# Routing and dispatch of the first batch in slots of the last batch's attention

**Trace summary.** One profiled execution on the slowest core, in us unless ns is written; L12 is line 12 of the kernel. 1 busy time (PEld: TensorE's weight loads), 2 busy tenths in 40 slices (PEclk: granted clock), 3 DMA queues, 4 the chain that ended last, 5 costly groups with the idle time before them and its releaser, 6 DMA issues. The chain is left out here.

```text
span 1357.7 us, 22695 instructions
## 1 busy us (share of the span) xinstructions
PE 1036.5 (76%) x6216; PEld 752.1 (55%) x6216; DVE 841.2 (62%) x2345; ACT 731.0 (54%) x2199; POOL 417.4 (31%) x428
## 2 busy tenths in 40 slices
PE   5888889889888998898987647542527999878780
PEld 5646655677546775466745434331315777666660
DVE  3236875777867668677678458777203444456666
ACT  2146756656666565657767313332316777666670
POOL 1000120111111102111011222777754666555560
PEclk8799998899988999888978666776759999999995
DMA  9195436833357244481211087222238565666655
GB/s 220 43 316 185 145 114 210 276 97 127 98 192 261 90 126 125 142 280 50 78 48 47 9 253 248 103 106 104 107 116 291 155 181 175 205 211 190 194 167 187
DMA packets 158757, 212.84 MB, mean 157 GB/s; under 512 B 33566, under 2 KB 113061, under 8 KB 156610
## 3 DMA queue, kind: packets, MB, share of 16 engines
q1 hardware_dynamic: 140962, 174.94, 41.4%
q0 software_dynamic: 15392, 34.72, 7.0%
q10 hardware_dynamic: 2312, 2.10, 0.5%
HBM read 110.37 MB, written 109.66 MB: 162 GB/s over the span
## 5 line engine op out<-in xcount | busy, mean ns | idle before, releaser
L554 ACT ACTIVATE pr<-ps,negm 128x128 f32<-128x128 f32 (+3 forms) x512 | 266.1, 527 | 198.2 <-DVE negm L783 196.4
L783 DVE TENSOR_REDUCE negm<-ps 128x2 f32<-128x256 f32 (+3 forms) x256 | 209.2, 817 | 85.6 <-PE ps L971 84.5
L1314 POOL DMA_INDIRECT y_rows<-x2t x192 | 189.6, 988 | 129.4 <-issue 65.4
L969 PE MATMUL ps<-k,q 128*128 128x128 f32 (+3 forms) x512 | 183.0, 417 | 33.5 <-ACT pr L554 26.2
L432 POOL TENSOR_TENSOR ysq<-y 128x512 f32<-128x512 f32 (+1 forms) x20 | 20.7, 1037 | 579.7 <-DVE y L737 579.7
L1379 ACT COPY hsh<-wres 128x512 f32 x192 | 118.8, 619 | 64.4 <-issue 58.6
L792 DVE SCALAR_TENSOR_TENSOR pr<-pr,coef 128x128 f32<-128x128 f32 (+3 forms) x256 | 149.3, 584 | 2.3
L1303 POOL DMA_INDIRECT x_pages<-wres,slot x128 | 125.5, 981 | 63.6 <-issue 34.0
L969 PEld LDWEIGHTS ps<-k,q 128*128 128x128 f32 x512 | 107.5, 212 | 62.6 <-ACT pr L554 41.4
L1795 PE MATMUL ps<-hsh,hid 128*128 128x256 f32 x384 | 126.9, 413 | 17.7 <-DVE hid L1641 12.9
L544 ACT COPY att_t<-ps 128x128 f32<-128x128 f32 (+3 forms) x256 | 111.3, 435 | 35.0 <-PE ps L981 17.2
(11 more groups left out here) (269 smaller groups left out, 1772.5 us busy)
## 6 DMA issues: line engine op xcount, KB each, us to landing
x_pages<-empty_row SPq DMA_DIRECT2D x48, 544.0 KB, 4.7
x2t<-x_pages SPq DMA_DIRECT2D x192, 128.5 KB
head_scratch<-qs SPq DMA_DIRECT2D x32, 512.0 KB, 3.9
head_scratch<-ks SPq DMA_DIRECT2D x32, 512.0 KB, 4.3
q<-head_scratch SPq DMA_DIRECT2D x128, 128.0 KB, 2.7
k<-head_scratch SPq DMA_DIRECT2D x64, 256.0 KB, 3.3
xraw<-in_x_dram SPq DMA_DIRECT2D x4, 2048.0 KB, 10.4
wsh<-y_rows SPq DMA_DIRECT2D x6, 1024.0 KB, 5.4
```

The costliest lines, as they stand in the source:

```text
L554: e = nc.scalar.activation(pr[:, n % 2, m, po[i]:po[i] + nk], score_view(i)[:, m, :], ACT.Exp, bias=negm[:, n % 2, i, m:m + 1], accum_out= ...
L783: nc.vector.tensor_reduce(negm[:, n % 2, i, :], score_view(i), AX_X, ALU.max, negate=True).then_inc(max_sb, 1)
L969: nc.tensor.matmul(dst[:, m, :], q4[:, n % QB, m, P * i:P * (i + 1)], k4[:, n % QB, 0:nk], start=True, stop=False)
L1314: nc.gpsimd.indirect_dma_start(ys[:, :], bass.IndirectOffsetOnAxis(xg[:, u, IDW:IDW + 1].bitcast(U32), 0), y[:, i % WB, :], None, bounds_c ...
```

**Starting point.**

| | before |
|---|---|
| median of three runs | 1357.36 us |
| profiled execution, its own time | 1359.51 us |
| its span | 1357.7 us |
| TensorE busy, matmuls | 1036.5 us (76%) |
| VectorE busy | 841.2 us (62%) |
| ScalarE busy | 731.0 us (54%) |
| GpSimd busy | 417.4 us (31%) |

**Reference program.**

```python
h = tok(x)                       # relu(x W0^T) * (x W1^T), then Wo^T
h = concatenate([cls_tok, h])    # 513 tokens in a batch
h = h + attn(layernorm(h))       # softmax(q1 k1) - lam * softmax(q2 k2), causal, 16 heads
x2 = layernorm(h)
scores = sigmoid(x2 @ router_w.T)
sfc = scores + correction_bias   # 8 groups of 8 experts; the best 4 groups, in them the best 8 experts
tidx = top_k(where(group_kept, sfc, 0), 8)
tw = scores[tidx] / (sum(scores[tidx]) + 1e-20) * 2.5
routed = sum over e of combine[:, e] * (relu(x2 @ up_w[e]) ** 2 @ down_w[e])
out = h + routed + relu(x2 @ shared_up_w) ** 2 @ shared_down_w
```

**Patch.** Of batch 0 (4 of the 17 row tiles) the sum, the normalisation, the logits, the routing up to its slots, the copies and the 32 scatters leave the second block and run in slots 0 to 50 of the last batch's attention, on the same engines. For that, tiles of the token network and projections of the first block share memory with the tiles of the second, and the two copy buffers (three before) lie in spare memory and in the values of a batch that is done. The transposed rows of batch 0 are kept in DRAM and read back.

In the second block the batches 1 to 3 are routed first. The weights of the chosen experts (`weigh`) and the shared expert of all batches come behind that on VectorE and TensorE; on ScalarE each batch's shared expert stands at a fixed place among the copies. The experts that load late lie at the other end of their memory. The functions `choose`, `count`, `pages`, `place`, `weigh`, `weights` hold the operations of before, some of them cut into stages.

```diff
+    STAGED = 1
...
+    XB = 2
...
+    def scatter(pool, t, js):
+        pool.wait_ge(id_sb, t + 1)
+        pool.wait_ge(xc_sb, 2 * t + 2)
+        pool.wait_ge(slot_sb, group_of[t] + 1)
+        for j in js:
+            nc.gpsimd.indirect_dma_start(
+                xs[:, :], bass.IndirectOffsetOnAxis(slot[:, t, j:j + 1].bitcast(U32), 0),
+                xc[t % XB][:, j, :], None).then_inc(xc_out[t % XB], 16)
+
+    def copies(act, t, part_):
+        m, js = rows[t], slice(TOPK // 2 * part_, TOPK // 2 * (part_ + 1))
+        if t >= XB:
+            act.wait_ge(xc_out[t % XB], 16 * TOPK * (t // XB))
+        act.wait_ge(nmr_sb, t + 1)
+        nc.scalar.activation(xc[t % XB][0:m, js, 0:D], acc[0:m, t, :].unsqueeze(1).to_broadcast([m, TOPK // 2, D]),
+                             ACT.Identity, bias=nmr[0:m, t:t + 1], scale=rrs[0:m, t:t + 1]).then_inc(xc_sb, 1)
...
+        v_second = sb("v_second", [P, NR * H * VD])
+        v = [over(NR, H * VD), v_second[:, :].rearrange("p (r n) -> p r n", r=NR)]
+        xc[1] = v_second[:, 0:TOPK * XW].rearrange("p (j n) -> p j n", j=TOPK)
...
+        LAST = SLOTS * (B - 1)
+        FIRST_LOAD = LAST - 20
+        sum_at = (LAST, LAST + 7)
+        scale_at = (LAST + 4, LAST + 11)
+        norm2_at = (LAST + 5, LAST + 12)
+        turn_slots = ((6, 7, 9, 12), (27, 28, 29, 30))
+        logit_at = (LAST + 13, LAST + 31)
+        keep_at = (LAST + 15, LAST + 33)
+        choose_at = (LAST + 14, LAST + 34)
+        rank_at = (LAST + 26, LAST + 44)
+        pages_at = ((LAST + 29, LAST + 31), (LAST + 47, LAST + 48))
+        place_at = ((LAST + 32, LAST + 33), (LAST + 49, LAST + 50))
+        weights_at = (LAST + 23, LAST + 45)
+        copy_at, scatter_at = LAST + 30, LAST + 35
+        piece_at[LAST + 4] = ("rwt", 0, 0)
...
+                if sl == FIRST_LOAD:
+                    sp.wait_ge(x_ps, DC * B)
+                    sp.wait_ge(h_out, 16 * NR * STAGED)
+                    sp.wait_ge(o_out, 16 * NR * STAGED)
+                    for g in range(STAGED):
+                        a, z = groups[g]
+                        sp.dma_start(acc[:, a:z, :], h_dram[g * T:g * T + S, :].rearrange("(t p) d -> p t d", p=P)
+                                     ).then_inc(h2_in[g], 16)
+                        sp.dma_start(o_first(g), o_dram[g * T:g * T + S, :].rearrange("(t p) d -> p t d", p=P)
+                                     ).then_inc(h2_in[g], 16)
...
+                if sl in keep_at[0:STAGED]:
+                    g = keep_at.index(sl)
+                    sp.wait_ge(x2t_sb, XT * (g + 1))
+                    sp.dma_start(x2_dram[g], x2_first[g]).then_inc(small_in, 16)
...
+                t, k = divmod(sl - scatter_at, TOPK // 2)
+                if 0 <= t < XT * STAGED:
+                    if k == 0:
+                        tag(pool, t)
+                    scatter(pool, t, range(2 * k, 2 * k + 2))
...
+                t, k = divmod(sl - copy_at, TOPK // 2)
+                if 0 <= t < XT * STAGED and k < 2:
+                    if t < XB:
+                        act.wait_ge(pool_c2, POOL_C2)
+                    copies(act, t, k)
...
+            def staged(kind, g, k):
+
+                t = XT * g + k
+                if kind == "sum":
+                    dve.wait_ge(clear_sb, 3)
+                    dve.wait_ge(h2_in[g], 2 * 16)
+                    add_rows(dve, t, o_first(g)[:, k, :])
+                    row_stats(dve, t)
+                    row_moments(dve, t)
+                elif kind == "norm":
+                    row_norm(dve, g, XT * g + 2 * k)
+                    row_norm(dve, g, XT * g + 2 * k + 1)
+                elif kind == "choose":
+                    choose(dve, g, k)
+                elif kind == "count":
+                    count(dve, g)
+                elif kind == "weights":
+                    weights(dve, g)
+                elif kind == "pages":
+                    dve.wait_ge(rk_sb, g + 1)
+                    pages(dve, g, rk[:, XT * NX:GT * NX], k)
+                elif kind == "place":
+                    place(dve, g, rk[:, 0:XT * NX].rearrange("p (t e) -> p t e", e=NX), k)
...
-            for g in range(B + 1):
+            for g in range(STAGED, B + 1):
                 for t in range(*groups[g]):
                     turned(t)
-                if g < 2:
+                if g < B - 1:
                     sigmoid(g)
-            for g in range(B + 1):
-                a, z = groups[g]
-                copies(a)
+            sigmoid(B - 1)
+            first = XT * STAGED
+            act.wait_ge(sum_sb, NT)
+            for t in range(first, NT - 1):
+                copies(act, t, 0)
+                copies(act, t, 1)
+                if t == first + 1:
+                    for g in range(STAGED):
+                        shared(g)
+                elif t % XT == XT - 1 and t < NT - 2:
+                    shared(t // XT)
+            nc.scalar.activation(xc_tail[:, :, 0:D], acc[0:B, NT - 1, :].unsqueeze(1).to_broadcast([B, TOPK, D]),
+                                 ACT.Identity, bias=nmr[0:B, NT - 1:NT], scale=rrs[0:B, NT - 1:NT]).then_inc(xc_sb, 1)
+            for g in (B - 1, B):
                 shared(g)
-                if g + 2 < B:
-                    sigmoid(g + 2)
-                for t in range(a + 1, z):
-                    copies(t)
...
+            for g in range(STAGED, NG2):
+                for k in range(8):
+                    choose(dve, g, k)
+                count(dve, g)
+                dve.wait_ge(fill_ps, g + 1)
+                for k in range(2):
+                    pages(dve, g, ps[:, BT, 0:NX], k)
+                dve.wait_ge(rank_ps, g + 1)
+                for k in range(2):
+                    place(dve, g, ps[:, BR, 0:(routed[g][1] - routed[g][0]) * NX].rearrange("p (t e) -> p t e", e=NX), k)
+                weights(dve, g)
+            dve.wait_ge(pool_c2, POOL_C2 + 3)
+            for k in range(2):
+                last = nc.vector.tensor_scalar(ended, ends[0:PAGES // 2, :, :].rearrange("p g e -> p (g e)"),
+                                               page_no[:, k:k + 1], 0.0, ALU.is_le, ALU.add, accum_out=e_col[:, k:k + 1])
+                if k == 0:
+                    link(dve, last)
+            last.then_inc(ecol_sb, 1)
             for g in range(NG2):
-                choose(g)
-                count(g)
-                if g:
-                    add_shared(g - 1)
-                pages(g)
-                place(g)
-                weigh(g)
-                if g == NG2 - 1:
-                    for k in range(2):
-                        last = nc.vector.tensor_scalar(ended[:, :], ends[0:PAGES // 2, :, :].rearrange("p g e -> p (g e)"),
-                                                       page_no[:, k:k + 1], 0.0, ALU.is_le, ALU.add,
-                                                       accum_out=e_col[:, k:k + 1])
-                        if k == 0:
-                            link(last)
-                    last.then_inc(ecol_sb, 1)
+                add_shared(g)
+                weigh(dve, g)
+            add_shared(NG2)
             dve.wait_ge(table_ps, 1)
-            link(nc.vector.tensor_copy(e_all[:, :], ps[0:1, BT, 0:PAGES]))
-            nc.vector.tensor_scalar(table[:, :], e_all[:, :], NX - 1, None, ALU.bitwise_and).then_inc(table_sb, 1)
-            for g in (NG2 - 1, NG2):
-                add_shared(g)
+            link(dve, nc.vector.tensor_scalar(e_all, ps[0:1, BT, 0:PAGES], float(FIRST), None, ALU.add))
+            nc.vector.tensor_scalar(table, e_all, NX - 1, None, ALU.bitwise_and).then_inc(table_sb, 1)
...
-            rank(0)
-            for g in range(NG2 - 1):
-                shared(g)
-                rank(g + 1)
+            for g in range(STAGED, NG2):
+                rank(g)
             pe.wait_ge(ecol_sb, 1)
             for k in range(2):
                 last = nc.tensor.matmul(ps[0:1, BT, PAGES // 2 * k:PAGES // 2 * (k + 1)], e_col[:, k:k + 1],
                                         ident[0:PAGES // 2, 0:PAGES // 2], start=True, stop=True)
             last.then_inc(table_ps, 1)
-            for g in (NG2 - 1, NG2):
+            for g in range(NG2 + 1):
                 shared(g)
             pe.wait_ge(table_sb, 1)
             pe.wait_ge(sacc_sb, NT)
...
```

More of the change, by code:

```diff
@@ L72, in vit_layer @@
     head_dram = nc.dram_tensor("head_scratch", [2, 2, NG, HG, 2, HS, 4, S], F32, kind="Internal").ap()
+    STAGED = 1
+    POOL_C2 = 10
+    NTI = PAGES
+    IDW = D
+    WC = DC * I + D
+    ROUND = 8388608.0
+    NG2 = B
+    XB = 2
+    NX2 = 4
+    GT = XT + 1
+    groups = [(XT * b, XT * (b + 1)) for b in range(B)] + [(NT - 1, NT)]
+    routed = groups[:B - 1] + [(XT * (B - 1), NT)]
+    group_of = [min(t // XT, B - 1) for t in range(NT)]
+    rows = [P] * (NT - 1) + [B]
+    row0 = [b * T + P * i for b in range(B) for i in range(XT)]
@@ new lines, in vit_layer, with part @@
+    h2_in = (h2_in0, h2_in1, h2_in2, h2_in3, h2_in4)
```

(227 more changed lines are left out.)

569 lines of the change are left out of this document (223 added, 346 removed).

**Forecast.** The prediction took two stretches to matter: the last batch's attention and the routing stretch ending with GpSimd's chain of scatters. Its sum was 1357 + 18 (attention) - 10 (second block) = 1365 us, range 1347 to 1380.

**After the run.** New time over old: 1.0083, so slower.

| | before | changed |
|---|---|---|
| median of 20 runs | 1357.98 us | 1371.01 us |
| ratio to before, 95% interval | | 1.0083 [1.0058, 1.0107] |
| span of the profiled execution | 1357.7 us | 1367.6 us |

The change makes the kernel 0.8% slower. The ratio is taken from fast runs alone, without the changed kernel's 1376.45 us, and is not the ratio of the two medians, 1.0096.

A forecast was written before the change was run, and what follows sets the result against it.

The forecast's parts named there:

- this pause: Second block: GpSimd stands still for over 30 us before the third tile's scatters, at about 891 us.
- a gain of 10 us: Second block: the first page's matmul comes near 1005 us, against 1014.8 before, so 10 us gained.
- the term that was mis-sized: Last batch's attention: added VectorE work and waits between in-order queues lengthen it by about 18 us.
- The cost of the work: Attention: VectorE gets some 27 us more work, of which its idle quarter takes perhaps half.
- The waits: Attention: waits between in-order queues, counted within the 18 us without a size of their own.
- the strongest other side: Attention slots absorb nearly all (+5 us), ScalarE reaches the third tile's copies early, 20 us remain gained: 1342 us; faster 0.2.
- the sum of +8 us: Whole kernel: 18 us lost in the attention less 10 us gained in the second block, 1357 to 1365 us.

**Why the prediction was right, and where its terms were off.**

The prediction said 1365 us, in a range of 1347 to 1380, with chances of 0.2 for faster, 0.32 for the same and 0.48 for slower; the kernel takes 1371.01 us against 1357.98, a ratio of 1.0083 [1.0058, 1.0107].

**The main cause.** The change takes 32 of 128 scatters and one of four routings out of the second block, and gains there only 5.5 us (from the second block's first sum to the first page's matmul 210.3 us, before 215.8), while the attention that hosts them grows by 24.6 us. The gain is lost to one piece in ScalarE's in-order queue: batch 0's shared expert stands behind the copies of two tiles, and TensorE can't start it before three routings of VectorE are done. ScalarE waits 44.4 us; meanwhile GpSimd has emptied both copy buffers and stands still for 35.35 us. With that piece put behind the copies of tile 9 instead of tile 5, and nothing else moved but the two pieces that follow it, the pause is gone, the first page's matmul comes 36.1 us earlier, and the kernel takes 1333.93 us, a ratio to before of 0.9808 [0.9767, 0.9849]: faster than before. So moving batch 0 pays, and the queue's order is what turned it into a loss. A smaller price stays with either order: the first page's matmul comes 13.3 us after the last scatter's start (13.6 with that piece moved), where it was 7.0 before, as batch 3's shared expert and its weighing now stand behind the last copies in the chain that ended last.

**The second block: mechanism right, size nearly.** The prediction read this pause from the diff: three routings ending near 880 us, the third tile's scatters at 891, over 30 us of standing still, the first page's matmul near 1005, a gain of 10 us. Measured and with the block's later start of 18.7 us taken off: the shared expert starts at 879.9, the third tile's scatters at 893.9, the first page at 1009.3. The gain was 5.5 us, so this term was 4.5 us too large; 2.9 us of that are there at the third tile's scatters. The clock has, by the trace, a part in it: TensorE was granted 0.50 of full speed while it waited for the routings, and the shared expert's first 16 matmuls took 9.68 us where the next batch's took 6.88. No run tests this part by itself.

**The attention: the term that was mis-sized.** The prediction put 18 us: half of some 27 us of VectorE work, and unnamed waits between in-order queues. The cost of the work came out: up to slot 33, by which all of batch 0's routing is done, the slots lose 13.1 us. There VectorE works 21.4 us more and fills 8.3 us of its idle time with it, rather less than half. That the work is what costs these 13 us is read from the trace; no run took the work out. (The prediction also had the attention begin near 620 us and VectorE busy for 14 to 15 of 20 us. It begins at 610.2, and VectorE was busy for 19.1 of 20 us from 700 to 720 us.) The waits, for which that left some 4.5 us of the 18, were mis-sized: 11.3 us are lost at slots 40 to 42. The step that was missing is that GpSimd also normalises heads in the attention, for the class tokens in slot 37. Four scatters of the first tile stand behind that in its queue, ScalarE's copy of the third tile in slot 38 waits for the buffer, and the exponentials wait behind the copy. It is the order of the queues and no lack of time: with the scatters laid around the normalisations the slots from 33 to 63 lose 1.1 us where they lost 11.5, and the kernel takes 1361.4 us (1353.82 before, on the same chip; 1.0044 [1.0007, 1.0082]). That interval overlaps the changed kernel's, so it is the trace that shows this gain and not the time. An edit that only put the copies and scatters of the last two tiles later gained nothing (1369.58 us), as VectorE then waited 8.7 us for the normalisation of slot 43 behind 12 scatters.

The Trainium skill, "DMA: Bandwidth & Descriptors", section "Anatomy of one DMA — SWDGE (gpsimd) path", says that DMA engines wait for no semaphore: any wait is in the issuing engine's queue before dispatch. The trace agrees: while GpSimd waited from 704.4 to 710.6 us for VectorE, no scatter went out; the four that ScalarE's copy needed were issued from 715.9 us on, and ScalarE stood still for them from 712.6 to 722.3.

**What the strongest other side would have needed.** It asked that the slots absorb nearly all of the work and that ScalarE reach the third tile's copies early, 1342 us. The first did not happen in any trace (12 to 14 us lost up to slot 33 in each); the second is what the move of the shared expert brings, and it is worth more than the 20 us that were thought: from the second block's first sum to the first page's matmul 179.0 us, before 215.8.

The profiled executions balance: -4.9 us before the last batch, +24.6 in its attention, -1.0 to the first sum, -5.5 to the first page, -3.3 in the pages, together +9.9 us, where the medians of the timed runs differ by 13.0. That the sum of +8 us came so near is in part luck. Its two terms both missed towards faster, by 6.6 and 4.5 us, and what hid it are -4.9 us before the last batch and -3.3 us in the pages, for which the prediction had no term. The -4.9 us lie within the 12.5 us by which the start of the last batch differs among traces of kernels that are alike up to there.

**What to carry to other kernels.**

When work moves to another stage, write down the queue of every engine in that stage, the lightly used one too, and look for pieces that wait for a result that comes late: everything behind them waits as well. Here two such pieces, one in ScalarE's queue and one in GpSimd's, cost 35 and 11 us, while the moved work itself lengthened its new stage by 13. And an edit that removes a wait from one engine is to be checked in the trace for where the wait went; the time alone said "no effect" where the wait had only changed engine.

**What the runs showed of the hardware.**

The clock of TensorE in the changed kernel's second block (us; busy us of PE, PEld, DVE, ACT, POOL; clock; DMA; GB/s):

```profile
874.00:898.00 24.00, 1.44 (x9) 0.88 (x10) 21.83 (x75) 0.00 (x0) 2.68 (x4) 0.50 0.05 17
898.00:912.00 14.00, 12.65 (x31) 6.20 (x30) 0.32 (x1) 7.32 (x11) 0.00 (x0) 0.79 0.00 0
912.00:930.00 18.00, 16.65 (x62) 11.34 (x61) 9.38 (x71) 9.31 (x12) 13.43 (x15) 1.00 0.28 102
```

While TensorE was busy for 1.44 of 24 us, the granted clock was 0.50, the 1.2 GHz level; when the shared expert came it was 0.79 on average over 14 us, and 1.00, the 2.4 GHz level, after that. The shared expert, moved behind a long wait, thus began at the lower level here.

A scatter of 128 rows of 1088 bytes takes GpSimd 0.96 us and 0.30 us until the next, 1.27 us in all, and lands 2.4 us after its issue (median; least 2.4, most 3.6), in the attention much as in the second block (medians 2.4 to 2.5). The Trainium skill, "DMA: Bandwidth & Descriptors", section "Anatomy of one DMA — SWDGE (gpsimd) path", gives 2.0 us plus the bytes over 436 GB/s, by which these 139 kB would take an estimated 2.3 us; the trace agrees.
